# Attention phase of a four-layer graph network: one spread of all heads, sums between the products, mask and part of the scaling on ScalarE

## The diff under test

It does five things in the attention phase. The 0/1 mask `eq` (is edge p's node lane n?) is made on ScalarE as Relu(1 - FAR * (lane - local)^2) in five operations, in place of one comparison on VectorE. Of the 20 channel groups that VectorE scales by an edge attribute, five are scaled by ScalarE while it copies them out of PSUM, tile by tile, and VectorE's one operation becomes two. The four heads' scores are spread in one go, all behind the wait for `m1_done`. The products of tiles 2 and 3 open the slot; those of tiles 0 and 1 of the following step stand ahead of `sums` at its end. Loads of the records also wait for the mask.

```diff
                 after(sp, pp_done, U * i + (b - U + 1))
+                after(sp, cmp_done, U * i + (b - U + 1))
...
             def ends(b, i):
                 m, c, q = U * i + b, b % 2, (U // 2) * i + b // 2
-                dve.wait_ge(rec_loaded[b], 16 * (i + 1))
-                after(dve, sums_done, m - U + 1)
-                nc.vector.tensor_tensor(eq[:, b], spread(e.lane[:, :], 1, G), spread(rec[:, b, :, LOCAL], 2, P),
-                                        ALU.is_equal).then_inc(cmp_done, 1)
...
                 zt = z[:].rearrange("p g t (c u) -> p g (t c) u", u=V)
-                nc.vector.tensor_tensor(zt, zt, spread(rec[:, b, :, BY:BY + 20], 3, V), ALU.mult)\
+                nc.vector.tensor_tensor(zt[:, :, 0:3], zt[:, :, 0:3], spread(rec[:, b, :, BY:BY + 3], 3, V), ALU.mult)
+                nc.vector.tensor_tensor(zt[:, :, 8:], zt[:, :, 8:], spread(rec[:, b, :, BY + 8:BY + 20], 3, V), ALU.mult)\
                     .then_inc(back_chain, 1)
...
+            def same(b, i):
+                m, c, q = U * i + b, b % 2, (U // 2) * i + b // 2
+                act.wait_ge(rec_loaded[b], 16 * (i + 1))
+                after(act, cmp_done, m)
+                for g in range(G):
+                    last = nc.scalar.activation(apart[:, g, :], e.lane[:, :], ACT.Square,
+                                                bias=rec[:, b, g, LOCAL:LOCAL + 1], scale=-1.0)
+                last.then_inc(apart_done, 1)
+                act.wait_ge(apart_done, m + 1)
+                after(act, sums_done, m - U + 1)
+                nc.scalar.activation(eq[:, b], apart[:, :, :], ACT.Relu, bias=1.0, scale=-FAR).then_inc(cmp_done, 1)
...
                         o = B[t % 2]
                         to = z[:, t].rearrange("p k w -> p (k w)")
-                        nc.scalar.copy(to[:, 3 * V:3 * D], o[:, V:3 * D - 2 * V])
+                        nc.scalar.mul(to[:, 3 * V:8 * V], o[:, V:6 * V], rec[:, b, t, ATTR:ATTR + 1])
+                        nc.scalar.copy(to[:, 8 * V:3 * D], o[:, 6 * V:3 * D - 2 * V])
...
-            pipeline(act, macros, (0, bring(range(G))), (1, values), (0, factor), (0, exps), (1, same_t), depth=U)
+            pipeline(act, macros, (0, bring(range(G))), (1, values), (0, factor), (0, exps), (1, same_t), (1, same), depth=U)
...
-            def spread_scores(pair):
-                def f(b, i):
-                    m, c, q = U * i + b, b % 2, (U // 2) * i + b // 2
-                    pe.wait_ge(lk_done, m + 1)
-                    after(pe, ex_done, m)
-                    after(pe, merged, m)
-                    if pair[0] == 2:
-                        pe.wait_ge(m1_done, min(m + 2, macros) if isinstance(m, int) else m + 2)
-                    for h in pair:
-                        r = slice(V * h, V * h + V)
-                        nc.tensor.matmul(score_of(h), e.ad[r, :], lk[r, c, :], start=True, stop=True)\
-                            .then_inc(spread_done, 1)
-                return f
+            def spread_scores(b, i):
+                m, c, q = U * i + b, b % 2, (U // 2) * i + b // 2
+                pe.wait_ge(lk_done, m + 1)
+                after(pe, ex_done, m)
+                after(pe, merged, m)
+                pe.wait_ge(m1_done, min(m + 2, macros) if isinstance(m, int) else m + 2)
+                for h in range(H):
+                    r = slice(V * h, V * h + V)
+                    nc.tensor.matmul(score_of(h), e.ad[r, :], lk[r, c, :], start=True, stop=True)\
+                        .then_inc(spread_done, 1)
...
             def sums(b, i):
                 m, c, q = U * i + b, b % 2, (U // 2) * i + b // 2
                 pe.wait_ge(pp_done, m + 1)
+                pe.wait_ge(cmp_done, m + 1)
                 for t in range(G):
                     last = nc.tensor.matmul(B[3][:, 0:NH], eq[:, b, t, :], pp[:, t, :],
                                             start=t == 0, stop=t == G - 1)
                 last.then_inc(sums_done, 1)
-            pipeline(pe, macros, (0, products((0, 1))), (0, spread_scores((0, 1))), (0, products((2, 3))), (0, spread_scores((2, 3))),
+            pipeline(pe, macros, (0, products((2, 3))), (0, spread_scores),
                      (1, turn((0, 1))), (1, turn((2, 3))), (1, alpha_value), (0, scores((0,))),
                      (1, gate), (0, scores((1,))), (1, value_v), (0, scores((2,))), (2, radial(0)), (0, scores((3,))),
-                     (2, radial(2)), (2, radial(3)), (2, radial(1)), (0, sums),
+                     (2, radial(2)), (2, radial(3)), (2, radial(1)), (1, products((0, 1))), (0, sums),
                      depth=U)
```

More of the change, by code:

```diff
@@ L1610, in attention_phase @@
         tg, vvt = sb("tanh_gate", [3 * V, G * P]), sb("gated_v", [3 * V, 2, G * P])
-        eq = sb("same_node", [P, U, G, P])
+        eq, apart = sb("same_node", [P, U, G, P]), sb("apart", [P, G, P])
         other, eq_t = sb("other_node", [P, 2, G * P]), sb("same_node_T", [P, 2, G * P])
@@ L1627, in attention_phase @@
         rest_loaded, rest_sent = sem("rest_loaded"), sem("rest_sent")
-        (pool_passed, dve_passed, cmp_done, other_done, eqT_done, msg_done, w1_done, f1_chain, m1_done, T_done, evac, al_done, vv_done,
+        (pool_passed, dve_passed, apart_done, cmp_done, other_done, eqT_done, msg_done, w1_done, f1_chain, m1_done, T_done, evac, al_done, vv_done,
          gate_done, raw_done, lk_done, tv_done, vst_done, tg_done, vvt_done, spread_done, max_done, old_done, diff_done,
@@ L1631, in attention_phase @@
              sem(n) for n in (
-                 "pool_passed", "dve_passed", "compared", "other_made", "same_T_made", "msg_made", "w1_made", "front_chain", "m1_made",
+                 "pool_passed", "dve_passed", "apart_made", "compared", "other_made", "same_T_made", "msg_made", "w1_made", "front_chain", "m1_made",
                  "m1_turned", "m1_copied", "alpha_val_made", "vv_made", "gate_made", "raw_copied", "leaky_made", "tanh_made",
```

## The computation

```python
msg_s = (s_n @ Ws_src)[src] + (s_n @ Ws_dst)[dst]      # same for vectors
w1 = rbf @ W_rbf
m1_s, m1_v = _cg_tp(msg_s, msg_v, y0, y1, ...)         # products of channels with the edge's 4 attributes
a = leaky((m1_s @ W_alpha).reshape(e, H, AS_))
a = jnp.sum(a * alpha_dot, axis=-1, keepdims=True)     # one score per edge and head, H = 4
amax = jax.ops.segment_max(a, dst, num_segments=n)
ex = jnp.exp(a - amax[dst])
...
val_s, val_v = ...                                     # gated values
m2_s, m2_v = _cg_tp(val_s, val_v, y0, y1, ...)
h = ...                                                # linear maps of m2, by head
agg = jax.ops.segment_sum(alpha * h, dst, num_segments=n)
```

## Baseline

| what | value |
|---|---|
| median of three executions | 22015.28 us |
| the profiled execution, its own time | 21935.23 us |
| its span | 21933.4 us |
| granted TensorE clock, mean | 0.933 of full speed |
| 12000 to 13000 us (attention): TensorE busy | 969.07 us |
| VectorE busy there | 988.25 us |
| ScalarE busy there | 563.71 us |
| GpSimd busy there (indirect transfers) | 811.27 us |
| granted TensorE clock there | 1.00 |

### Its profile

The page is one execution under the profiler, slowest core; times in us unless marked ns, Lnnn a source line. Parts: engine busy times, 40 slices in busy tenths (PEclk is TensorE's granted clock), DMA queues, the critical chain, the costliest instruction groups (busy, mean ns, idle before and its releaser), DMA issues. The chain is left out here.

```text
span 21933.4 us, 289089 instructions
## 1 busy us (share of the span) xinstructions
PE 16436.7 (75%) x71478; PEld 10703.4 (49%) x71478; DVE 15768.2 (72%) x29707; ACT 7192.3 (33%) x22162; POOL 14402.6 (66%) x12485
## 2 busy tenths in 40 slices
PE   3000067777776899999999999996888867777898
PEld 2000034444444555555555555554555555555677
DVE  4670056666664799999999999996555546566589
ACT  0000011111111455555555555553444422222222
POOL 0787765565562688888888888885777757777200
PEclk9999998888885899999999999997999989999867
DMA  3111133333333333333333333333554554444300
GB/s 145 60 40 56 56 81 98 98 98 98 98 98 66 82 92 93 93 94 92 93 92 93 94 93 93 92 93 89 145 144 143 145 122 114 114 115 115 67 13 10
DMA packets 1677631, 2038.37 MB, mean 93 GB/s; under 512 B 738646, under 2 KB 1178186, under 8 KB 1666966
## 3 DMA queue, kind: packets, MB, share of 16 engines
q0 software_dynamic: 550672, 962.87, 18.5%
q1 hardware_dynamic: 1106630, 999.26, 14.6%
q10 hardware_dynamic: 20160, 74.11, 0.8%
HBM read 1376.36 MB, written 658.69 MB: 93 GB/s over the span
## 5 line engine op out<-in xcount | busy, mean ns | idle before, releaser
L1692 POOL DMA_INDIRECT att_from_src<-table_src,att_records x1808 | 2558.0, 1415 | 690.2 <-issue 548.9
L1692 POOL DMA_INDIRECT att_from_dst<-table_dst,att_records x1808 | 2505.5, 1386 | 550.9 <-issue 550.9
L1464 POOL DMA_INDIRECT rad_gathered<-table,rad_records x1808 | 1795.3, 993 | 1420.1 <-DMA rad_records<-records 843.8
L671 PE MATMUL lin_total<-lin_terms,lin_same_node 128*128 128x320 f32 x7232 | 2091.8, 446 | 428.5 <-issue 286.5
L787 PE MATMUL mes_total<-mes_terms,mes_same_node 128*128 128x272 f32 x7232 | 1864.3, 415 | 644.6 <-DVE mes_terms L751 643.3
L614 POOL DMA_INDIRECT lin_gathered<-table,lin_records x1808 | 1915.4, 1059 | 606.9 <-issue 502.7
L724 POOL DMA_INDIRECT mes_terms<-h,mes_records x1808 | 1908.9, 1056 | 608.9 <-issue 520.5
L376 POOL DMA_INDIRECT records<-bucket_records,bucket_place_i x1616 | 1786.6, 1106 | 649.8 <-issue 492.1
L787 PEld LDWEIGHTS mes_total<-mes_terms,mes_same_node 128*128 128x128 f32 x7232 | 1409.3, 199 | 1099.4 <-DVE mes_terms L751 629.7
L671 PEld LDWEIGHTS lin_total<-lin_terms,lin_same_node 128*128 128x128 f32 x7232 | 1379.9, 195 | 1140.3 <-issue 538.5
L656 ACT ACTIVATE lin_terms<-lin_gathered,lin_records 128x160 f32<-128x160 f32 x3616 | 1201.6, 414 | 1307.6 <-DMA lin_gathered<-table,lin_records 1264.0
(11 more groups left out here) (321 smaller groups left out, 39383.3 us busy)
## 6 DMA issues: line engine op xcount, KB each, us to landing
sums<-lin_sums SPq DMA_DIRECT2D x452, 320.0 KB
sums<-mes_sums SPq DMA_DIRECT2D x452, 272.0 KB
att_row<-features_ordered SPq DMA_DIRECT2D x452, 256.0 KB
sums<-rad_sums SPq DMA_DIRECT2D x452, 192.0 KB
features_ordered<-rad_turned SPq DMA_DIRECT2D x452, 166.0 KB
att_rbf<-features_ordered SPq DMA_DIRECT2D x452, 160.0 KB
rad_records<-records SPq DMA_DIRECT2D x452, 128.0 KB
att_records<-records SPq DMA_DIRECT2D x452, 128.0 KB
```

The costliest lines, as they stand in the source:

```text
L671: last = nc.tensor.matmul(total[b % 2][:, k, 0:HALF], eq[:, b % 2, g, :], terms[:, b % 2, g, 2 * k:2 * k + 2, :].rearrange("p k w -> p (k ...
L1464: pool.indirect_dma_start(out=rows_g[:, b, g, :], out_offset=None, in_=e.tab0[:, :], in_offset=bass.IndirectOffsetOnAxis(ap=rec[:, b, g, S ...
L1692: pool.indirect_dma_start(out=to[:, c, g, :], out_offset=None, in_=table[:, :], in_offset=bass.IndirectOffsetOnAxis(ap=rec[:, b, g, col:co ...
```

## Timing with the edit

Run time stayed within half a per cent, down by 0.42%.

| | before | after |
|---|---|---|
| median of six executions | 22020.42 us | 21928.01 us |
| lowest to highest | 21988.33 to 22068.03 | 21885.38 to 21974.82 |
| profiled execution, its own time | 21935.23 us | 21948.22 us |

The changed kernel is faster: ratio 0.9958, 95% interval 0.9941 to 0.9975, 92 us less. The two profiled executions don't show it: that of before was quicker than any of the six in the table, 85 us under their median. So the traces are read by steps and not by their spans.

What follows compares the result with a forecast made beforehand. All four spreads waiting for the next step's messages close a ring of 17.0 us, today's step, so saved work becomes waits; late maxima add 452 x 0.1 = 45 us: 22,060 us, 8 times in 10 between 21,800 and 22,230.

Steps and rivals of the forecast that it cites:

- the ring: Attention loop: all four spreads wait for the next step's messages, closing a path through TensorE and VectorE, 17.0 us.
- late maxima: Scores of tile 0 may wait for the maxima, which start later behind the messages: 0.1 us more a step.
- the wider spread: TensorE spreading four heads in one go: adds 0.1 us between the second spread and the end of the radial weights.
- TensorE's idle microsecond before the spreads: TensorE was to idle about a microsecond a step after the two late products.
- The work saved: Per attention step: VectorE some 1.2 us less, TensorE about 0.9 us less, ScalarE about 2.5 us more.
- The loads left: By busy time alone, the attention step would be near 15.9 us.
- Four spreads: Four heads spread together on TensorE: about 1.25 us expected, where a pair takes 1.13 us.
- Sum 17.0 us, today's step: Attention loop: pieces from spread through radial weights, products, sums, merge, messages and handovers sum to 17.0 us, equal to today's step.
- The way to the other side: Slack taken for work; step follows VectorE's load down 0.5 us, 226 us less, 21,790 us; faster by over 0.2%: 0.30.

## Review

### Why the prediction missed the direction

Forecast were 22,060 us, slightly slower, with 21,800 to 22,230 as the range. Measured were 21928 us, 92 less than before (ratio 0.9958, 0.9941 to 0.9975): inside the range, and on the other side of the kernel before.

**Main cause of the outcome.** Two opposite effects. Mask and part of the scaling on ScalarE took 1.1 us a step off a VectorE that was busy in 2962 of 3000 us; with that part alone the kernel took 21728.3 us, 277 less than before. TensorE's new order closed a ring of waits (spreads, turns and radial weights on TensorE, early products, sums, VectorE's merge and last messages, spreads); alone it made the kernel 173 us slower, 22178.0 us. The two sum to -104, and -92 was measured. That the ring is what sets the step in the changed kernel is shown by a swap that changes no work: with VectorE's merge put behind the last messages the kernel took 21641.9 us, 286 less than the changed one.

**The ring: right in kind, about 0.1 us too long.** It was forecast from single pieces as 17.0 us, plus perhaps 0.1 for late maxima. In the trace after the median step is 16.98 us, and the medians of the links sum to 16.97. From the spreads to the early products 10.67 + 0.1 was forecast and 10.90 measured, for the products 1.83 and 1.74, for the sums with a handover to the merge 1.38 and more, measured 1.41, for the merge and the last messages with a handover 2.84 and more, measured 2.92. Within the first of these the wider spread cost 0.02 us and not 0.1, and the late maxima about 0.3 and not 0.1 (TensorE's alpha product begins 2.5 us after the first turn, 2.3 before, and the scores 0.1 us later behind it). TensorE's idle microsecond before the spreads (1.3) and VectorE's before the merge (0.98) are where they were placed.

**The work saved: right in size.** VectorE was to lose 1.2 us a step and lost 1.1. TensorE was to save 0.9 and its busy time fell by 1.1. ScalarE was to gain 2.5 us and gained 2.2. The loads left were put near 15.9 us a step; by the rows they are 15.7 and 15.4, and nothing in the forecast hung on it. Four spreads were to take 1.25 us: from their start to the first turn it was 1.08, about as much as a pair took before (1.06). The Trainium skill, "TensorE: Matmul & The Clock Gate", "Part 3: Packing small matmuls", says that matmuls on different 32-row groups of the array run at the same time; the trace agrees, with 1.08 us for four against 1.06 for two.

**The step that failed: "Sum 17.0 us, today's step".** The new ring, a sum of undisturbed pieces, was set equal to 3000/176 = 17.0, an average of the old loop that holds its disturbances; with 0.1 more for the maxima, that made the new step 0.1 us the longer. What the runs showed: the old loop's median step was 16.89 us in one profiled execution and 16.94 in another, its mean 17.04 and 17.18. What lay between was largely VectorE's waits for gathered rows, 0.17 and 0.30 us a step. The changed kernel has none of these waits, and its mean, 17.01, is 0.03 above its median. So the old loop was compared by its mean and the new one by its pieces: median against median the ring did cost 0.04 to 0.09 us, mean against mean the step got 0.03 to 0.17 us shorter. A reason lies near, that the ring leaves VectorE idle for over a microsecond every step and late rows arrive within that time. It is argued and not shown: with the new order alone the idle time before the merge was 0.4 us a step and 0.14 us of these waits were left.

**The base: taken from the quickest execution.** The trace was of an execution of 21935 us, the forecast was added to a median of 22015 us. The 80 us stood in the table. Part of them may well have been the attention: a second trace of the unchanged kernel, with a span of 22043 us, has 54 us more in it. By it the mean step fell from 17.18 to 17.01, 77 us in 452 steps; by the first trace it fell by 14 us. How much of the 92 us comes from which disturbance isn't settled by two traces of the old kernel.

**The way to the other side** was described as slack in the ring, with a step following VectorE's load down by 0.5 us. It had the right sign and not the right cause: the ring had no slack. With VectorE's merge put behind the last messages, which takes those messages out of the ring, the step did come down, to a median of 16.13 us, against 15.7 us of work on VectorE.

### What to carry to other kernels

When an engine's stages are reordered to save its time, add up the closed paths through all engines, not the loads alone: here both loads fell by about a microsecond a step and the median step stayed at 16.9 to 17.0 us. Work between two dependent stages is cover; moving it elsewhere can cost more than it saves: with mask and scaling alone the kernel was 200 us faster than with TensorE's new order added. A reordering on the engine that waits may cut the ring without any change of work (286 us here), and a new loop is to be compared with the old one median to median and mean to mean, by more than one trace.

### What the runs showed of the hardware

An indirect gather that GpSimd starts while VectorE is inside its product or its half sums, operations with two SBUF inputs, takes until that operation ends, and then about 0.82 us more. In the kernel before (8000 to 14500 us) the some 720 gathers of message rows that overlapped no operation with two SBUF inputs took 0.95 us on average; the 381 begun inside the 2.82 us product took 2.82, with 2.00 of the product still to run, and the 382 begun inside the half sums (the addition of 1.49 us after it) took 1.70, with 0.88 to run. The 379 that were begun before one of the two and were still running when it started took 0.95: a gather that starts first isn't held up. In the changed kernel the means were 1.37 (0.56 to run) inside the longer of the two shorter products and again 1.70 (0.88) inside the half sums. From the timeline before, the product and then a gather:

```profile
12512.65 2.82 DVE L1795 TENSOR_TENSOR att_products<-att_products,att_records 128x2560 f32<-128x2560 f32 x1
...
12513.46 2.84 POOL L1692 DMA_INDIRECT att_from_dst<-table_dst,att_records  x1 [0.30 <-issue]
```

The gather ends at 12516.30, 0.83 us after the product. GpSimd's busy time fell by 1.1 us a step although its instructions are the same: its gathers of message rows took 1.4 us less and the others 0.3 more. The shorter product alone doesn't give all of that, since with mask and scaling alone, and TensorE's old order, GpSimd was still busy for 13.3 us a step, against 12.8 in the changed kernel; it counts as well where in VectorE's operations a gather begins. GpSimd now waits 1.0 us a step for records. Whether that is because it gets ahead, or because the loads of the records now wait for the mask too, no run tells. The Trainium skill, "SBUF — State Buffer", "Who interferes with whom", says that a VectorE instruction with two SBUF inputs contends with a GpSimd instruction that reads SBUF; the trace's rows name the records, from which the gathers take their row numbers, as their input, and the numbers above agree. The same section has it that a probe showed no such stall of descriptor generation under `tensor_tensor`, with a reason marked as inferred; for indirect gathers the measurement differs and decides.

That this is also what made gathers late in the old kernel is argued and not shown. VectorE waited for gathered rows 0.17 and 0.30 us a step in the two traces before, 0.29 with mask and scaling alone, 0.19 with the merge behind the last messages, and 0.14 with TensorE's new order alone. No such waits were seen in the changed kernel, in the one with the early products put back behind the sums, or in the one with the spreads in two pairs again, where VectorE waits for TensorE for about a microsecond in every step.
